# Reordering the front of a two-layer graph kernel: evictions, statistics and the first attention unit

## What was changed

Three streams are reordered in the front, and two calls are swapped on VectorE at the seam between layer 0 and the attention layers. TensorE runs unit `p - 3` behind pair `p` in place of `p - 2`, starting behind the fourth pair; the unit left over runs after the last pair. ScalarE evicts the products of a pair before it works on a unit's leaky and exp, and takes a unit's high part behind the pair's G parts. VectorE takes H's low parts ahead of the statistics for the first two pairs and behind them for the others; the variances and scales of statistics part 2 (tiles 6 to 9) move from the first pair to the second, and a unit's low part goes ahead of the next pair's transposed low part. At the seam `wh_low(3)` goes ahead of `post_scales(PAIRS - 1)`. No instruction is added or taken away. `PAIRS` and `UNITS` are 13.

```diff
@@ -657,25 +657,26 @@
             for p in range(PAIRS):
                 if p == 1:
                     spread_left()
-                if p >= 2:
-                    leaky0(p - 1)
-                    exp0(p - 1)
                 g_high(p, 0)
-                if p == PAIRS - 1:
-                    high0(p - 1)
                 g_high(p, 1)
+                if p >= 3:
+                    high0(p - 3)
                 if p < PAIRS - 1:
                     transposed_high(p + 1)
+                if p >= 3:
+                    leaky0(p - 2)
+                    exp0(p - 2)
+                h2_high(p, 0)
                 if p == 1:
                     left_sums()
+                h2_high(p, 1)
+                if p == 2:
                     leaky0(0)
                     exp0(0)
-                if 2 <= p < PAIRS - 1:
-                    high0(p - 1)
-                h2_high(p, 0)
-                if p == 1:
-                    high0(0)
-                h2_high(p, 1)
+            high0(UNITS - 3)
+            leaky0(UNITS - 2)
+            exp0(UNITS - 2)
+            high0(UNITS - 2)
             leaky0(UNITS - 1)
             exp0(UNITS - 1)
 
@@ -1041,32 +1042,41 @@
             nc.vector.tensor_tensor(WX[:, 1, :, GX:WC], WRAW0[:, :, GX:WC], WX[:, 0, :, GX:WC].bitcast(F32),
                                     ALU.subtract).then_inc(w_ready, 1)
             for p in range(PAIRS):
-                if p >= 2:
-                    mask0(p - 1)
                 g_low(p, 0)
                 g_low(p, 1)
+                if p == 1:
+                    variances(LN_CHAIN[0], *LN_PARTS[LN_CHAIN[0]], 4)
+                if p >= 3:
+                    low0(p - 3)
                 if p < PAIRS - 1:
                     transposed_low(p + 1)
+                if p < 2:
+                    h2_low(p, 0)
+                    h2_low(p, 1)
+                if p == 1:
+                    scales(LN_CHAIN[0], *LN_PARTS[LN_CHAIN[0]])
                 if p in LN_STATS:
                     t0, t1 = LN_STATS[p]
                     for i, (a, b) in enumerate(X_PARTS):
                         if a <= t0 < b or a < t1 <= b:
                             dve.wait_ge(x_in[i], 16)
                     statistics(t0, t1)
-                if p in LN_CHAIN:
+                if p and p in LN_CHAIN:
                     i = LN_CHAIN[p]
                     variances(i, *LN_PARTS[i], 3 + sum(b <= LN_PARTS[i][1] for a, b in LN_STATS.values()))
-                if p == 1:
+                if p >= 3:
+                    mask0(p - 2)
+                if p >= 2:
+                    h2_low(p, 0)
+                    h2_low(p, 1)
+                if p == 2:
                     mask0(0)
-                if p == PAIRS - 1:
-                    low0(p - 1)
-                h2_low(p, 0)
-                if 1 <= p < PAIRS - 1:
-                    low0(p - 1)
-                h2_low(p, 1)
-                if p in LN_CHAIN:
+                if p and p in LN_CHAIN:
                     i = LN_CHAIN[p]
                     scales(i, *LN_PARTS[i])
+            low0(UNITS - 3)
+            mask0(UNITS - 2)
+            low0(UNITS - 2)
             mask0(UNITS - 1)
 
             def xt_low(u):
@@ -1284,8 +1294,8 @@
             wh_low(2)
             q_low(0)
             post_norm(PAIRS - 1)
+            wh_low(3)
             post_scales(PAIRS - 1)
-            wh_low(3)
             wh_low(4)
             wh_low(5)
             for v in range(STEPS):
@@ -1451,10 +1461,10 @@
                 if p == 0:
                     pe.wait_ge(w_ready, 1)
                 products_h(p)
-                if p == 2:
+                if p == 3:
                     pe.wait_ge(ones_set, 2)
-                if p >= 2:
-                    unit0(p - 2)
+                if p >= 3:
+                    unit0(p - 3)
 
             def transpose_w(l):
                 if l == 0:
@@ -1666,7 +1676,7 @@
                                                    Y[:, k, h * P:(h + 1) * P], IDN[:, :])
                 last.then_inc(t5_mm, 1)
 
-            for n in range(UNITS - 2, UN):
+            for n in range(UNITS - 3, UN):
                 unit0(n)
                 k = n - (UN - UNITS)
                 if k >= 2:
```

## The program it belongs to

```python
h = jnp.maximum(_layernorm(x), 0.0)           # x: 3327 x 256, adj: 3327 x 3327, 0/1
x = x + graph_layer(h, adj)                   # L0, below
h = jnp.maximum(_layernorm(x), 0.0)
x = x + two_attention_layers(h, adj, W_stack)  # L1

# L0
type_sum = adj @ x                            # attn_a, attn_b: sigmoid([type_sum, x] @ W.T + b)
h = x @ W_sa
scores = (h @ a_sa[0, :256])[:, None] + (h @ a_sa[0, 256:])[None, :]
e = jnp.where(adj != 0, jnp.exp(-leaky_relu(scores, 0.01)), 0.0)
x_a = (e / (e.sum(1) + 1e-5)) @ h
x_b = adj @ (x @ W_gcnb) + b_gcnb
return sigmoid(attn_a * x_a + attn_b * x_b)

# L1, twice
Wh, Ws = split(x @ W)
x = leaky_relu((softmax(Wh @ Ws.T) * adj) @ Wh + x, 0.01)
```

## The kernel as it stood

| | us |
|---|---|
| Median of 3 runs (lowest, highest) | 1556.11 (1555.24, 1556.95) |
| Profiled execution, its own time | 1556.08 |
| Span of that execution | 1554.3 |
| TensorE busy | 1530.9 (98%) |
| VectorE busy | 1134.8 (73%) |
| ScalarE busy | 1067.8 (69%) |
| GpSimd busy | 982.8 (63%) |

### Its profile

One profiled execution on the slowest core, in us unless ns is written; L12 is line 12 of the kernel. 1 busy time (PEld: TensorE's weight loads), 2 busy tenths in 40 slices (PEclk: granted clock), 3 DMA queues, 4 the chain that ended last, 5 costly groups with the idle time before them and its releaser, 6 DMA issues.

```text
span 1554.3 us, 34619 instructions
## 1 busy us (share of the span) xinstructions
PE 1530.9 (98%) x12824; PEld 1524.6 (98%) x12824; DVE 1134.8 (73%) x2119; ACT 1067.8 (69%) x2079; POOL 982.8 (63%) x886
## 2 busy tenths in 40 slices
PE   6999999999999999999999999999999999999998
PEld 5999999999999999999999999999999999999998
DVE  7757666676675677777777777867777777777775
ACT  5689899899984566666666666656666666666666
POOL 4312222222210488888888888847888888888885
PEclk9999999999999999999999999999999999999999
DMA  4354444544430134444434435622344334444343
GB/s 159 70 105 127 117 116 121 147 120 117 118 100 28 37 93 106 105 107 106 106 105 107 105 107 164 196 55 83 105 106 106 106 102 104 105 106 106 104 108 109
DMA packets 98423, 166.92 MB, mean 107 GB/s; under 512 B 16079, under 2 KB 29134, under 8 KB 97998
## 3 DMA queue, kind: packets, MB, share of 16 engines
q1 hardware_dynamic: 70208, 116.84, 28.1%
q0 software_dynamic: 24336, 44.31, 11.9%
q10 hardware_dynamic: 3710, 3.56, 0.7%
HBM read 152.05 MB, written 12.62 MB: 106 GB/s over the span
## 4 chain that ended last, share of the span: by engine, by line
PE 93%; DVE 2%; POOL 1%; ACT 1%; issue 1%; DMA 1%; SPq 0%; DVEq 0%; ACTq 0%; POOLq 0%
PE PS L1361 36%; PE PS L1575 9%; PE PS L1577 9%; PE PS L1582 9%; PE PS L1429 5%; PE PS L1438 5%; PE PS L1434 5%; PE PS L1428 5%; PE PS L1433 5%; DMA STGT<-adjt 1%; POOL X L539 1%; POOL FR L546 0%; DMA X<-xt 0%; DVE AF L1168 0%; DVE ROW L905 0%
## 5 line engine op out<-in xcount | busy, mean ns | idle before, releaser
L546 POOL TENSOR_TENSOR FR<-AF,FR 128x512 fp32r<-128x512 f32 x338 | 451.1, 1335 | 117.5 <-ACT FR L757 113.3
L1361 PE MATMUL PS<-FR,RB 128*128 128x256 f32 x3900 | 515.8, 282 | 0.3 <-ACT X L711 0.2
L1361 PEld LDWEIGHTS PS<-FR,RB 128*128 128x128 f32 x3900 | 483.4, 189 | 1.7 <-ACT X L711 1.7
L539 POOL TENSOR_TENSOR X<-X,ROW 128x512 f32<-128x512 f32 x283 | 371.4, 1313 | 78.8 <-ACT ROW L767 78.8
L1575 PE MATMUL PS<-FR,RA 128*128 128x256 f32 x1300 | 326.2, 284 | 0.1
L1577 PE MATMUL PS<-FR,RA 128*128 128x256 f32 x1300 | 321.4, 280 | 0.0
L1168 DVE TENSOR_TENSOR AF<-PS,AJ 128x512 f32<-128x512 f32 x338 | 231.1, 684 | 59.5 <-ACT PS L723 50.0
L711 ACT ACTIVATE X<-PS 128x512 f32<-128x512 f32 x272 | 162.3, 597 | 154.9 <-DVE AF L1100 147.7
L488 POOL DMA_DIRECT2D STGT<-adjt x169 | 90.5, 536 | 279.6 <-PE PS L1438 279.6
L1100 DVE TENSOR_TENSOR AF<-PS,AF 128x512 f32<-128x512 f32 x286 | 196.4, 687 | 94.7 <-PE PS L1361 92.0
L1575 PEld LDWEIGHTS PS<-FR,RA 128*128 128x128 f32 x1300 | 245.0, 188 | 0.2 <-DVE RA L1082 0.2
(11 more groups left out here) (175 smaller groups left out, 2352.4 us busy)
## 6 DMA issues: line engine op xcount, KB each, us to landing
AJ<-adjt SPq DMA_DIRECT2D x338, 256.0 KB, 2.7
STGT<-adjt POOLq DMA_DIRECT2D x169, 256.0 KB, 3.0
xt_scratch<-ROW SPq DMA_DIRECT2D x11, 512.0 KB, 2.6
RB<-xt_scratch SPq DMA_DIRECT2D x11, 512.0 KB, 6.1
x_scratch<-X ACTq DMA_DIRECT2D x13, 256.0 KB, 2.6
ROW<-x_scratch SPq DMA_DIRECT2D x13, 256.0 KB, 3.3
out<-ROW SPq DMA_DIRECT2D x12, 256.0 KB, 3.4
ROW<-rec_scratch SPq DMA_DIRECT2D x23, 128.0 KB, 3.9
```

The costliest lines, as they stand in the source:

```text
L539: nc.gpsimd.tensor_tensor(slot, slot, MB.unsqueeze(1).broadcast_to([P, 2, 256]), ALU.subtract)\
L546: nc.gpsimd.tensor_tensor(LO[g % 2], WA[g % 2], HI[g % 3].bitcast(F32), ALU.subtract)\
L1361: last = nc.tensor.matmul(out, stationary(a, k), moving(b, k), start=(k == 0 and i == 0), stop=(k == K - 1 and i == 2))
```

## On the chip

Change in run time: +0.52%.

| | before | after |
|---|---|---|
| Median of 5 runs, us | 1555.24 | 1564.24 |
| Lowest to highest, us | 1554.2 to 1556.95 | 1561.79 to 1565.15 |
| Profiled execution, own time, us | 1556.08 | 1564.51 |
| Span, us | 1554.3 | 1562.7 |

The changed kernel is slower: its time is 1.0052 of the kernel before, with a 95% interval of 1.004 to 1.0064. TensorE's busy time went from 1530.9 to 1532.9 us, so 6.4 of the 8.4 us of span are TensorE waiting.

What follows compares the result with a forecast made beforehand. TensorE was taken to bound the kernel nearly everywhere, with gaps in the first 35 us and near 490 us. Gains of 3.1 us (seam) and 1.2 us (front) summed to 4.3 us off: 1551.8 us, range 1549.6 to 1554.0.

Steps and rivals of the forecast that it cites:

- 3.1 at the seam: Near 490 us: 1.5 us off TensorE's 2.02 us wait, plus 1.6 us from the clock staying up.
- 1.2 in the front: First 35 us: 5.0 us of old waits and lost clock removed, 3.8 us of new waits added.
- the slow case: Clock falls at both places anyway, each new front wait is a microsecond longer: 1558.4 us; slower given 0.02.
- Moving unit 0 itself costs nothing: In the front: the move of unit 0 was put at no cost in time.
- 3.8 us of new waits: In the front: 1.3 at fourth pair's transposes, 1.1 at fifth's, 1.0 behind mask and scales, 0.4 before third pair's products.
- 4.0 us of old ones: TensorE's front waits to vanish: 1.2 us for left sums' spread; 0.7, 0.7, 1.4 behind exponentials of units 0 and 1.
- 1.0 us of low clock: In the front: clock of 0.72 for 5 us with 3.60 us of work, a loss the change would remove.
- the walk of VectorE's order: In the front: VectorE's new order stepped through with old durations, giving 3.8 us of new TensorE waits.

## Looking back

### Why the prediction was wrong

The prediction was a gain of 4.3 us, 3.1 at the seam and 1.2 in the front; the kernel became 9.0 us slower by the medians of five runs, and 8.2 us slower than the median of 19 runs of the kernel before, 1556.1 us. Even the slow case that was given, 1558.4 us, held only a clock that falls all the same and longer waits in the front.

**The step that failed** is "Moving unit 0 itself costs nothing". TensorE runs each unit of layer 0 behind a later pair than before, and GpSimd's stream, which the diff doesn't touch, was arranged for the old place:

```python
for p in range(PAIRS - 2):
    normalise(p + 2)                  # its result: the transposes of pair p + 2
    ...
    if p >= 2:
        load_unit(p - 2 + NSTG)       # waits until unit p - 2 is done
```

The load that waits for unit n stands ahead of the normalisation of pair n + 5. Before, unit n ran behind pair n + 2, so GpSimd had a whole pair's work of TensorE between that load and the transposes of pair n + 5. After, unit n runs behind pair n + 3, and those transposes follow just 12 matmuls later, about 1.6 us. In that time GpSimd has to issue the load (0.58 us) and normalise two tiles (1.08 us), with semaphores between. It doesn't fit by 0.65 us, and it can't be hidden, since TensorE waits for GpSimd and GpSimd for TensorE in turn.

**Main cause, shown from both sides.** With GpSimd's loads put one pair later and all else of the change kept, the kernel took 1553.8 us, 10.4 us less than the changed kernel. With only GpSimd's loads put one pair earlier in the kernel before, which makes the same ring, it took 1570.6 us, 14.5 us more than the kernel before.

Two traces, of the changed kernel and of the one with later loads, show where the time goes. GpSimd's first load that waits for a unit starts at 33.72 and 36.82 us. The second store of the left sums (one term of the attention scores per row, which goes out to memory and comes back broadcast to all partitions) ends the pairs, and is issued at 94.04 and 87.15 us. So this stretch takes 60.3 us in place of 50.3. Eight pairs take 6.6 us from load to load in place of 5.74, which is 6.9 us. The wait shown is 0.65 of each 0.86 us; the transposes now also start behind the modelled end of the matmuls ahead, 2.2 us behind their start and not 1.4. Most of the other 3.1 us goes in one of these pairs: a wait of 1.46 us, where VectorE's scales had waited 3.99 us for a root that GpSimd took behind its load, and a clock of 0.66 with 3.54 us of work, 1.2 us.

Of these 10.0 us, 6.9 are left at the store, since the changed kernel's trace was 3.1 us ahead at unit 0. Most of that lead arose ahead of the ring's first wait, at 35.5 us: at 14 us, where the two programs are still the same, 24 matmuls took 3.16 us in one trace and 4.68 in the other, and from 30 to 35 us the clock was 1.00 in one and 0.68 in the other, 1.3 us.

At the seam the same matmuls start at 500.43 and 490.50 us, so 3.0 us more went between: a wait of 2.04 us in place of 0.49 for a unit whose load took 12.93 us in place of 11.39, and the granted clock of 0.93 and 0.73 over the ten microseconds around it, 1.6 us. Behind the seam the difference stays, 10.1 us of span.

The Trainium skill, "TensorE: Matmul & The Clock Gate", section "Architectural detail: the array is 16× 32×32, not 1× 128×128", says that each of GpSimd's cores takes its instructions strictly first in, first out. The trace agrees: the normalisation at 40.99 us had its tile free from 36.2 us on, when the transposes ahead of it ended, and ran 4.8 us later, behind the load.

**The seam was right in kind and nearly in size.** The swap of two calls on VectorE at the seam between layer 0 and the attention layers was put at 3.1 us, a wait cut from 2.02 to half a microsecond and the clock kept up. With the swap alone the kernel took 1553.6 us against 1556.1, 2.5 us less, with an interval of 1.1 to 4.0 us; the wait is 0.46 us and the clock 1.00.

**The front without the ring was near in its waits, and its clock stays open.** 3.8 us of new waits were forecast in place of 4.0 us of old ones and 1.0 us of low clock. With GpSimd's loads one pair later the new waits are 0.28, 0.94, 1.05 and 1.02 us, 3.3 in all, so the walk of VectorE's order was near. In that trace the clock isn't won back: it is 0.68 from 30 to 35 us with 3.98 us of work, 1.3 us. In the changed kernel the four waits were much the same, 0.49, 0.97, 1.04 and 1.02 us, and the clock stayed at 1.00 there, as forecast. One trace of each doesn't tell which is the rule. The reordered front with later loads and the swap takes 1553.8 us, and the swap alone 1553.6, so the front order itself gains nothing that was measured; the intervals are too wide to rule out the 1.2 us forecast for it.

**What stays open** is why the late load took longer in the changed kernel, and so whether the 3.0 us behind the pairs come from the ring. That load was issued 0.88 us behind the store of the left sums in that kernel and with later loads alike, and landed 13.8 and 12.3 us behind that store's issue. In the changed kernel it came in 2.2 us after the broadcast that follows the store had been issued, in the other 0.6 us after. With the loads one pair earlier in the kernel before, which has the ring too, the load beside that store was issued 2.0 us behind it, took 10.48 us, and made TensorE wait 0.72 us, with the clock at 1.00 behind it. So the ring doesn't bring the long wait every time; one trace of each is too little to say more.

### What to carry to other kernels

When work is moved in one engine's program, list every wait on its semaphores in all the others, those that the diff leaves alone included. An engine with slack in the profile (GpSimd, 63% busy) ends up in the ring as soon as a gated instruction stands in its stream ahead of one that the mover needs next. Count the instructions between the two on the moved engine, and compare them with the time of what the other engine has to do there.

### What the runs showed of the hardware

A load of 256 KB that GpSimd issues lands after 3.0 us by the median. Beside the store of the left sums, 6 KB in elements of four bytes, whose end SyncE waited for from 94.04 to 105.64 us, it took 12.93 us in the changed kernel, and 10.3 to 11.4 us in the traces of the other four. The Trainium skill, "Trainium Kernel Development and Optimization", section "Key Constraints", says that DMAs of all issuing engines share the same 16 DMA engines and interleave. The trace agrees: SyncE issued the store and GpSimd the load, and the load took four times its median.

A wait of 2.0 us between full stretches was followed by a lower granted clock (0.83 in the 490 to 500 us of the kernel before, 0.61 after the 2.06 us of the kernel with earlier loads), while one of 0.46 us at the seam was not, and neither were the waits of 0.65 us, one to every 6.6 us. In between, either came: behind four much alike waits of 0.28 to 1.05 us, between 19 and 32 us, the clock was 1.00 from 30 to 35 us in the changed kernel and 0.68 with later loads.

GpSimd's normalisation of a pair takes 1.08 us in the changed kernel and 1.52 us with later loads, where, at 38.58 us, it runs beside VectorE's subtraction for a unit's low part; no run here shows that this is the cause.
